# Attention scores: a side of 64 partitions for each head of a pair, and P.V in four steps

## What was changed

Head a of a pair gets partitions 64a to 64a + 63: 2 rows of shift, 9 of constants, 48 of products, 59 in all, in both stacks. The two heads' score matmuls thus use different halves of the partitions. The constant rows of the keys are made by small matmuls (pairs 0 and 1) or by GpSimd (the others) in place of ScalarE. The band tables have 64 rows for a head in two slots, in place of 96 rows in one. The bias table shares its zeroed zones, and no near bias is filled in. Both heads' scores of a unit are issued in one tick, their bands partly in the next; the lag of the exponentials goes from 6 ticks to 7, and P.V of the first three groups is four steps of 512 columns.

```diff
-SHIFT_LAG, LOADED_LAG, EXP_LAG = 2, 3, 6
+SHIFT_LAG, LOADED_LAG, EXP_LAG = 2, 3, 7
-FIRST_EXPS = (11, 13, 15, 17, 20, 22, 24, 27)
+FIRST_EXPS = (11, 13, 15, 17, 21, 23, 25, 29)
-PV_STEPS = ((0, 0, LEN),) + tuple((kb, half * HALF, (half + 1) * HALF) for kb in range(1, NB) for half in range(HALVES))
-PV_UNITS, LAST_PV_UNITS = (5, 6, 7, 8, 9, 10, 11), (6, 7, 8, 9)
+PV_STEPS = tuple((kb, 0, LEN) for kb in range(NB))
+PV_UNITS, LAST_PV_UNITS = (5, 7, 9, 11), (6, 7, 8, 9)
...
+            def k_control(p, bank):
+
+                pe.wait_ge(k_diag_ready, p + 1)
+                for a in range(2):
+                    mm = pe.matmul(bank[SIDE * a:SIDE * a + CHUNK, :], k_diag[:, p, SIDE * a:SIDE * a + CHUNK],
+                                   bits(slice(0, P), BC_KEYS, LEN), start=False, stop=True)
+                return mm
...
+                side = slice(SIDE * a, SIDE * a + ROWS)
                 for c in range(CHUNKS):
                     first = qb * P + c * CHUNK
                     mm = pe.matmul(ps_max[n % 2][c * CHUNK:(c + 1) * CHUNK, :],
-                                   q_stack[0:MAX_ROWS, 2 * p + a, first:first + CHUNK], k_stack[0:MAX_ROWS, p, :],
-                                   start=True, stop=True)
+                                   q_stack[side, p, first:first + CHUNK], k_stack[side, p, :], start=True, stop=True)
...
+                side = slice(SIDE * a, SIDE * a + ROWS)
                 for c in range(CHUNKS):
                     first = kb * P + c * CHUNK
-                    pe.matmul(ps_exp[e % 2][c * CHUNK:(c + 1) * CHUNK, a, :], k_stack[0:EXP_ROWS, p, first:first + CHUNK],
-                              q_stack[0:EXP_ROWS, 2 * p + a, :], start=True, stop=False)
-
+                    pe.matmul(ps_exp[e % 2][c * CHUNK:(c + 1) * CHUNK, a, :], k_stack[side, p, first:first + CHUNK],
+                              q_stack[side, p, :], start=True, stop=False)
+
+            def exp_band(e, a, slot):
...
                     mm = pe.matmul(ps_exp[e % 2][c * CHUNK:(c + 1) * CHUNK, a, kb * P:kb * P + width],
-                                   bits(slice(0, PARTS * CHUNK), BC_CHUNK, CHUNK), band, start=False, stop=True)
+                                   bits(side, BC_CHUNK, CHUNK), band, start=False, stop=slot == BAND_SLOTS - 1)
...
-                p = shift_pair_at(t)
-                if p is not None and p not in DIRECT_PAIRS:
-                    transpose_shift(p)
                 e = exp_unit_at(t)
-                if exp_unit_at(t - 1) is not None:
-                    exp_scores(exp_unit_at(t - 1), 1)
                 if e is not None:
                     exp_scores(e, 0)
+                    exp_scores(e, 1)
+                    exp_band(e, 0, 0)
+                e = exp_unit_at(t - 1)
+                if e is not None:
+                    exp_band(e, 0, 1)
+                    exp_band(e, 1, 0)
+                    exp_band(e, 1, 1).then_inc(exp_scored, 1)
...
+            for p in range(FIRST_PAIRS):
+                nc.gpsimd.tensor_scalar(k_diag[:, p, :], bits(slice(0, P), BC_IDENT, P), k_scale[:, p:p + 1], None,
+                                        ALU.mult).then_inc(k_diag_ready, 1)
```

More of the change, by code:

```diff
@@ L173, in bit_constants @@
     bits = np.zeros((P, BC_COLS), np.uint16)
-    for r in range(PARTS * CHUNK):
+    for r in range(P):
         bits[r, BC_CHUNK + r % CHUNK] = BF16_ONE
@@ L396, in max_tile, with zones @@
             return n // TILES, n % TILES // 2, n % 2
-        def near_columns(p):
-            return (bias_tab[:, 2 * p:2 * p + 2, 0:TAB_BAND],
-                    near_bias[:, 2 * p:2 * p + 2].unsqueeze(2).broadcast_to([P, 2, TAB_BAND]))
+        def zones(first, end):
+            return bass.AP(bias_tab, first * TAB_END, [[TABS, P], [TAB_END, end - first], [1, TAB_BAND]]).bitcast(F32)
         def half_blocks(half):
@@ L451, in write_image, with load_stacks @@
                 apart = slots[1] - slots[0] if len(slots) > 1 else 1
-                rows = image[t][first // HD:end // HD].rearrange("h (d s) t -> (h d) s t", s=SLOTS)
-                sp.dma_start(rows[:, slots[0]:slots[-1] + 1:apart, :],
+                rows = image[first // HD:end // HD].rearrange("h (d s) t l -> (h d) s t l", s=SLOTS)
+                sp.dma_start(rows[:, slots[0]:slots[-1] + 1:apart, t, :],
                              parts[first:end, t, part, :].unsqueeze(1).broadcast_to(
                                  [end - first, len(slots), LEN])).then_inc(written[t], 16)
[L457 to L461, removed]
+            def load_stacks(p):
+                sp.wait_ge(k_ctrl_ready, p - FIRST_PAIRS + 1)
                 for a in range(2):
-                    sp.dma_start(q_stack[QK_ROWS * a:QK_ROWS * (a + 1), 2 * p + a, :], image[0][2 * p + a]
+                    sp.dma_start(stack[SIDE * a + CTRL:SIDE * a + ROWS, :, p, :], image[2 * p + a]
                                  ).then_inc(stacks_loaded[p], 16)
@@ L467, in load_shift @@
                 sp.wait_ge(shift_copied, p - FIRST_LOADED + 1)
-                sp.dma_start(q_stack[SHIFT_ROW:SHIFT_ROW + SHIFTS, 2 * p:2 * p + 2, :],
-                             shift_rows[p % 2][:, :]).then_inc(shift_loaded[p % 2], 16)
+                for a in range(2):
+                    sp.dma_start(q_stack[SIDE * a:SIDE * a + SHIFTS, p, :],
+                                 shift_rows[p % 2][a * SHIFTS * NB:(a + 1) * SHIFTS * NB, :]
+                                 ).then_inc(shift_loaded[p % 2], 16)
             def pack_output(g):
@@ L503, in _ @@
             sp.wait_ge(band_stored, 16)
[L504 to L508, removed]
+            load_band(0, FIRST_PAIRS)
+            for t in (1, 0):
+                sp.wait_ge(next_image_written[t], 16 * PARTS)
+            load_stacks(FIRST_PAIRS)
             load_tab(FIRST_PAIRS)
-            load_k_stack(FIRST_PAIRS + 1)
-            load_q_stacks(FIRST_PAIRS + 1)
+            load_stacks(FIRST_PAIRS + 1)
             load_tab(FIRST_PAIRS + 1)
@@ L592, in transpose_shift_rows @@
                     pe.wait_ge(k_stacked, 2)
-                    pe.wait_ge(q_stacked, 4)
+                    pe.wait_ge(q_stacked, 1)
                 elif p == 1:
@@ L597, in transpose_shift_rows @@
                     pe.wait_ge(proj_bias_ready, 1)
[L598 to L601, removed]
+                for qb in range(NB):
+                    for a in range(2):
+                        mm = pe.matmul(direct_bank(p, a)[SIDE * a:SIDE * a + SHIFTS, qb * P:(qb + 1) * P],
+                                       shift_parts[p % 2][:, a, :, qb], bits(slice(0, P), BC_IDENT, P),
                                        start=True, stop=True)
-                    mm.then_inc(rows_transposed, 1)
+                        if qb == NB - 1:
+                            mm.then_inc(rows_transposed, 1)
             def transpose_shift(p):
@@ L638, in exp_scores @@
+            def exp_band(e, a, slot):
+                p, kb = e // NB, e % NB
+                if e == 0 and a == 0 and slot == 0:
+                    pe.wait_ge(band_loaded[0], 32 * PARTS)
+                    pe.wait_ge(band_zeroed, 2)
+                if e == FIRST_PAIRS * NB and a == 0 and slot == 0:
+                    pe.wait_ge(band_loaded[1], 32 * PARTS)
+                side = slice(SIDE * a, SIDE * (a + 1))
                 for c in range(CHUNKS):
                     width = min(BAND - (P - CHUNK) + c * CHUNK, LEN - kb * P)
-                    first = (2 * p + a) * BAND + BAND - 1 - (P - CHUNK - c * CHUNK)
@@ L641, in exp_scores @@
-                    band = bass.AP(band_tab, first, [[HEADS * BAND, PARTS * CHUNK], [-1, width]])
+                    last = BAND - 1 - (P - CHUNK - c * CHUNK)
+                    band = bass.AP(band_tab, SIDE * a * BAND_SLOTS * PAIRS * BAND + (slot * PAIRS + p) * BAND + last,
+                                   [[BAND_SLOTS * PAIRS * BAND, SIDE], [-1, width]])
                     mm = pe.matmul(ps_exp[e % 2][c * CHUNK:(c + 1) * CHUNK, a, kb * P:kb * P + width],
-                                   bits(slice(0, PARTS * CHUNK), BC_CHUNK, CHUNK), band, start=False, stop=True)
@@ L689, in _ @@
                       start=True, stop=True).then_inc(line_projected, 1)
-            pe.matmul(ps_exp[0][:, 1, 0:HEADS], onehot_sb[:, BAND_LINE - 1:BAND_LINE].broadcast_to([BUCKETS, P]),
-                      rb_sb[:, :], start=True, stop=True).then_inc(near_projected, 1)
+            for a in range(2):
+                mm = pe.matmul(ps_exp[0][:, 1, 0:PAIRS], onehot_sb[:, BAND_LINE + a * P:BAND_LINE + (a + 1) * P],
+                               rb_sb[:, a::2], start=a == 0, stop=a == 1)
+            mm.then_inc(const_projected, 1)
             keep_warm(ps_max[0][:, :], WARM_NORM)
@@ L708, in _ @@
                           start=True, stop=True).then_inc(qk_projected, 1)
-                if n == FIRST_Q_PIECES - 1:
-                    for a in range(2):
-                        mm = pe.matmul(ps_exp[1][0:EXP_ROWS, 0, 0:PAIRS],
```

(36 more changed lines are left out.)

279 lines of the change are left out of this document (133 added, 146 removed).

## The program it belongs to

```python
# x: (8, 512, 128); 16 heads of 8 dimensions; rel_bias: (32, 16)
def layer(x):
    h = layernorm(x)
    q, k, v = (heads(h @ w.T + b) for w, b in ((wq, bq), (wk, bk), (wv, bv)))
    scores = einsum('bhqd,bhkd->bhqk', q, k) / sqrt(8)
    attn = softmax(scores + rel_bias[bucket(key - query)])   # 0 ahead of the query
    x = x + einsum('bhqk,bhkd->bhqd', attn, v) @ wo.T + bo
    z = layernorm(x)
    z_before = z shifted by one token
    r = sigmoid(mix(z, z_before, mu_r) @ W_r.T)
    k = square(relu(mix(z, z_before, mu_k) @ W_k.T))
    return x + r * (k @ W_v.T)
```

## Where the time went without the edit

| | |
|---|---|
| time, median of 3 runs | 93.33 us (93.04 to 94.02) |
| span of the profiled execution, slowest core | 91.4 us (cores 89.8 to 91.4) |
| PE busy | 83.2 us (91%) |
| DVE busy | 69.7 us (76%) |
| ACT busy | 59.1 us (65%) |
| POOL busy | 28.6 us (31%) |
| granted TensorE clock | 0.992 to 1.000 of full speed |
| DVE ps_max L1043, first and last start | 15.9 and 64.7 us |
| chain that ended last, by engine | PE 58%, DVE 26%, DMA 4%, ACT 3% |

### One profiled run, no edit

The page is one execution under the profiler, slowest core; times in us unless marked ns, Lnnn a source line. Parts: engine busy times, 40 slices in busy tenths (PEclk is TensorE's granted clock), DMA queues, the critical chain, the costliest instruction groups (busy, mean ns, idle before and its releaser), DMA issues.

```text
span 91.4 us, 3015 instructions; the slowest of 8 cores (89.8 to 91.4 us)
## 1 busy us (share of the span) xinstructions
PE 83.2 (91%) x1224; PEld 47.9 (52%) x1224; DVE 69.7 (76%) x212; ACT 59.1 (65%) x92; POOL 28.6 (31%) x60
## 2 busy tenths in 40 slices
PE   5989899999999899999998999998999999999900
PEld 2233644445635334487534676444684798647800
DVE  4488098998599998989999989999656309884640
ACT  0476492466859998479895598976769940098500
POOL 7998968991071010045013110105100500000000
PEclk9999999999999999999999999999999999999999
DMA  2950855883699879540351460100100000000011
GB/s 52 188 116 10 79 153 121 56 171 78 51 157 318 164 166 227 91 81 22 89 46 27 91 45 8 25 11 5 25 11 0 7 0 0 0 0 0 7 57 61
DMA packets 8957, 6.44 MB, mean 70 GB/s; under 512 B 2829, under 2 KB 8846, under 8 KB 8942
## 3 DMA queue, kind: packets, MB, share of 16 engines
q1 hardware_dynamic: 8606, 6.03, 36.0%
q10 hardware_dynamic: 336, 0.20, 0.7%
HBM read 4.60 MB, written 1.48 MB: 67 GB/s over the span
## 4 chain that ended last, share of the span: by engine, by line
PE 58%; DVE 26%; DMA 4%; ACT 3%; issue 3%; POOL 0%; DVEq 0%; SPq 0%
DVE ps_max L1043 16%; PE ps_max L582 11%; PE ps_out L670 9%; PE ps_exp L635 8%; DMA rb_sb<-rel_bias 4%; PE ps_exp L642 3%; PE ps_max L543 3%; PE ps_exp L559 3%; ACT probs L849 2%; PE ps_max L809 2%; DVE maxes L1043 2%; PE ps_misc L670 2%; PE ps_out L762 2%; PE ps_max L679 2%; PE ps_exp L553 2%
## 5 line engine op out<-in xcount | busy, mean ns | idle before, releaser
L1043 DVE CUSTOM_DVE_ANT_0 ps_max<-ps_max,bias_tab 128x512 f32<-128x512 f32 x64 | 42.8, 712 | 3.3 <-PE ps_max L582 2.2
L849 ACT ACTIVATE probs<-ps_exp 128x1024 f32<-128x1024 f32 x32 | 32.5, 1024 | 9.5 <-PE ps_exp L642 9.2
L582 PE MATMUL ps_max<-k_stack,q_stack 96*32 96x512 bf16 x256 | 27.4, 384 | 1.3 <-DVE maxes L1043 1.0
L635 PE MATMUL ps_exp<-q_stack,k_stack 116*32 116x512 bf16 x256 | 26.7, 381 | 0.3 <-ACT probs L849 0.3
L642 PE MATMUL ps_exp<-band_tab,bc_bits 96*32 96x128 bf16 (+4 forms) x256 | 19.5, 240 | 0.0
L670 PE MATMUL ps_out<-probs,v_sb 128*32 128x256 f32 (+1 forms) x200 | 18.5, 404 | 0.0
L582 PEld LDWEIGHTS ps_max<-k_stack,q_stack 96*32 96x32 bf16 x256 | 7.7, 93 | 13.8 <-DVE maxes L1043 8.8
L642 PEld LDWEIGHTS ps_exp<-band_tab,bc_bits 96*32 96x32 bf16 x256 | 9.5, 97 | 3.4
L635 PEld LDWEIGHTS ps_exp<-q_stack,k_stack 116*32 116x32 bf16 x256 | 9.3, 95 | 3.5 <-ACT probs L849 1.3
L1244 POOL CAST shift_parts<-maxes 128x8 bf16<-128x8 f32 x8 | 1.5, 189 | 26.7 <-issue 16.1
L1043 DVE DVE_READ_ACCUMULATOR2_ANT maxes<- 128x1 f32 x64 | 9.0, 141 | 0.0
(11 more groups left out here) (143 smaller groups left out, 114.3 us busy)
## 6 DMA issues: line engine op xcount, KB each, us to landing
bias_tab<-bias_line_dram SPq DMA_DIRECT2D x8, 128.0 KB, 5.2
k_stack<-k_image SPq DMA_DIRECT2D x6, 96.0 KB, 3.2
q_stack<-q_image SPq DMA_DIRECT2D x12, 48.0 KB, 2.0
band_tab<-band_line_dram SPq DMA_DIRECT2D x3, 180.0 KB, 5.0
q_stack<-qconst SPq DMA_DIRECT2D x2, 144.0 KB
w_sb<-weights SPq DMA_DIRECT2D x2, 128.0 KB, 3.3
y<-y_sb SPq DMA_DIRECT2D x2, 128.0 KB, 2.2
k_image<-parts SPq DMA_DIRECT2D x1, 192.0 KB, 5.0
```

Source lines behind the costliest of these rows:

```text
L582: mm = pe.matmul(ps_max[n % 2][c * CHUNK:(c + 1) * CHUNK, :], q_stack[0:MAX_ROWS, 2 * p + a, first:first + CHUNK], k_stack[0:MAX_ROWS, p, ...
L635: pe.matmul(ps_exp[e % 2][c * CHUNK:(c + 1) * CHUNK, a, :], k_stack[0:EXP_ROWS, p, first:first + CHUNK], q_stack[0:EXP_ROWS, 2 * p + a, :] ...
L849: nc.scalar.activation(probs[g % 2][:, p % 2, :, kb, :], ps_exp[e % 2][:, :, :], ACT.Exp).then_inc(exped, 1)
L1043: nc.vector.tensor_tensor_reduce(ps_max[n % 2][:, :], ps_max[n % 2][:, :], window, 1.0, -3.0e38, ALU.add, ALU.max, maxes[p % 2][:, a, qb:q ...
```

## A guess before measuring

The prediction took VectorE and TensorE in lockstep, TensorE scoring only two tiles ahead, to bound the kernel from first maximum to last. Its terms, +0.3 - 0.8 + 0.2 - 0.7 = -1.0 us, gave 92.3 us, range 90.6 to 94.2.

## Measured

The kernel now needs 7.1% more time.

The changed kernel takes 100.56 us (median of 4 runs, 100.21 to 103.5) against 93.59 us for the kernel before: ratio 1.071, 95% interval 1.064 to 1.078. In some executions the cores of one die run longer at a lower granted clock; the ratios and their intervals leave these out (one of the four here), the medians and ranges do not, and a kernel with hardly any others has no ratio. The profiled execution spans 98.9 us on its slowest core (96.3 to 98.9), against 91.4 us.

What follows compares the result with a forecast made beforehand.

Steps and rivals of the forecast that it cites:

- control matmuls at the start: Start of the kernel: the control rows add two matmuls before the first tile, making it 0.3 us later.
- The middle gains nothing, perhaps loses 0.3 us.: Middle: 0.86 us P.V blocks overrun the two buffered tiles; four ticks cost 2.97 us against about 2.9; +0.2 in the sum.
- Fewer selections and shorter transposes give back about 0.8 us by the eleventh tile.: First tiles: less selection and transpose work wins back about 0.8 us by the eleventh tile; -0.8 in the sum.
- Up to 0.22 us per exponential unit.: Exponentials' score matmuls, between maxima: two heads of a pair share 0.22 us of TensorE time, which would shorten VectorE's waits.
- Cheaper scores remove the gaps, about 0.8 us: Tail: gaps between the eight last exponentials go, about 0.8 us; issue one tick later takes some back; -0.7 in the sum.
- The strongest way to the other side: Bands split later, six smaller transfers, pair-2 stacks queued behind: if 2 us late, exponentials and pair 2 stall, 94.4 us.

## Review

### Why the prediction was wrong

The forecast was 92.3 us, a gain of about 1 us; the kernel takes 100.56 us, a loss of 7.0 us. The sign was wrong.

**The main cause, the largest of three, is work on GpSimd that the prediction gave no term to.** Its sum was +0.3 for control matmuls at the start, -0.8 for fewer selections, +0.2 for the middle and -0.7 for the tail; work of GpSimd stood beside it as a risk only. The new layout needs key constants made by GpSimd: a chain of small operations and 1.2 us of diagonals that now come ahead of the split of the bands (begun at 11.89 in place of 7.05 us), and four fills of key constants, 1.6 us each, that come ahead of the split of pair 1's maxima. Two waits follow. SyncE, which issues the transfers in order, stands 3.7 to 4.6 us at the band split, and TensorE stands up to 1.7 us at pair 1's transposes. VectorE's maxima, numbered as tiles 0 to 63, show what that costs. With P.V's steps as before the change, tile 8 to 40 takes 26.6 to 27.1 us against 24.1, about 2.6 us more. With the fills spread over the pairs and SyncE's writes of the query and key images issued ahead of its wait as well, four cores took 24.0 us, all of that loss gone; three took 24.6 to 24.7 and one 27.2. Spreading or moving the fills without the change of SyncE's order made the kernel no faster. The other way round, holding only the band split back in the kernel before took it from 93.16 to 98.15 us. All eight cores then wait 0.9 to 2.5 us for the rows of the softmax shift, which SyncE loads, and on four the clock falls to half.

**"The middle gains nothing, perhaps loses 0.3 us."** The change issues P.V, the product of the probabilities with the values, in whole blocks of 512 columns. The step was right in kind, such blocks make VectorE wait, and wrong in size. Four ticks (one tile each) were put at 2.97 us; after the change they take 3.29 us (tile starts at 42.01 and 45.30), against 2.9 before. The bias bands' matmuls of that tick were put at 0.1 us; from the maximum's matmuls to P.V it is 0.38 us, the maximum's own 0.22 in it. The block was put at 0.86 us and holds TensorE for 1.00. Nor did the sum follow the step: 2.97 in place of 2.9 us is 0.8 us over twelve blocks, and the sum has 0.2. With P.V back in seven pieces the changed kernel took 97.81 us (ratio 1.049 in place of 1.071), so the blocks cost 2.1 us; alone in the kernel before they cost 2.4 us (95.55 against 93.11). The trace of before had such a block with its wait of 0.40 us. The kernel before has three of them and the changed one twelve, so nine more cost at most 3.6 us by that row: the size of the loss could have been read off.

**"Fewer selections and shorter transposes give back about 0.8 us by the eleventh tile."** The first tiles were to gain 0.8 us and lose 0.3 us to two control matmuls. From tile 0 to tile 11 the kernel took 9.1 us before and 10.3 us after on the slowest cores. The missing term is what TensorE pays when it goes from matmuls on 64 partitions to matmuls on 128: 0.1 us each way, twice in each of the first ticks. The Trainium skill, TensorEngine Tiling (Array Packing), Key Properties, says that a change of the tiling mode drains TensorE; the trace agrees, with the step from a maximum to a selection (on 128 rows) 0.32 us when the maximum is on 64 rows and 0.23 us when it is on 96. In the kernel before, narrowing only the maxima from 96 to 64 rows took tile 0 to 8 from 6.0 to 7.3 us and the kernel from 93.58 to 103.0 us. The changed kernel needs 7.6 us there on its slowest core, so at most some 0.3 us are left to the control matmuls and the packing of the selections.

**"Up to 0.22 us per exponential unit."** TensorE does get that time back where the two heads of a pair share it. Twelve score matmuls of 512 columns and four bands pass in 0.39 us, and the score matmuls of the exponentials fell from 26.7 to 19.1 us of busy time. The Trainium skill, TensorE: Matmul & The Clock Gate, Why this matters for your kernels, has matmuls on distinct row groups run concurrently, with starts at most 4 ns apart; the trace agrees, with the maximum's at 44.85 us and the other head's at 44.86. But the kernel could hardly use it: with P.V in seven pieces, tile 40 to 63 takes 18.7 us against 18.8. VectorE's pace of 0.65 us a tile leaves little to win there, and a P.V block holds TensorE 1.00 us in place of 0.86 in the new layout, which fits a change of rows ahead of it; how the two share is not measured.

**"Cheaper scores remove the gaps, about 0.8 us", in the tail.** From the start of the last tile to the end of P.V it takes 11.45 us, 0.35 longer. The four steps alone made it 11.5 us in the kernel before, and with seven pieces in the changed kernel it is 11.3, so the cheaper scores gave nothing back there. Why the gaps stay was not tested.

**The strongest way to the other side** was named rightly: bands split later on GpSimd, transfers queued behind. It was priced at 94.4 us, 2.1 over the forecast; in the changed kernel this way cost about 2.6 us, and alone in the kernel before 5.0, as half clock came with the waits. The larger fault is that it was taken for a chance where it could be read: in the trace of before the chain on GpSimd took 3.1 us (12.40 to 15.5 us), and the new kernel's program runs it ahead of the bands.

The three measured terms are 2.6, 2.1 and 1.3 to 1.6 us, 6.0 to 6.3 of the 7.0. Beside them the slowest core starts its first tile 1.5 us later, at 17.4 us, and wins 1.1 us behind P.V; neither was tested. The late starts go with slow matmuls on TensorE: in both kernels the late cores are those on which six matmuls of the warm-up take 2.77 us in place of 1.48, and those that start at 17.1 us or later in the changed kernel are slow in the four projection matmuls as well (1.9 to 2.05 us in place of 1.10). Why the change makes that stretch longer stays open.

The half clock has no fixed price. With the bands held back in the kernel before, two cores waited 2.2 us alike, and the one that ran 3.4 us at half clock took 1.4 us longer for tile 24 to 40 (15.6 against 14.2). With matmuls of zeros added to the changed kernel the clock stayed at 0.996 to 1.000, but the kernel took 101.57 us. That prices the clock and the added matmuls together.

### What to carry to other kernels

Before a layout that frees the busiest engine is taken, follow the work that it moves onto an idle one up to the queues that wait for it: GpSimd was 31% busy in the kernel before, but SyncE and TensorE waited in order for what came behind its new work. Count the changes between matmuls on 64 and on 128 partitions as matmul time, and use one row mode for neighbours or group them. Where an engine with two buffers paces the kernel, keep each piece of the other engine's work well below what two buffers cover (1.30 us here, for all of a tick's work); two pieces of some 0.43 us did better than one of 0.86, by 2.1 and 2.4 us of the whole.

### What the hardware showed

- A change of rows costs TensorE about 0.1 us each way: 0.32 against 0.23 us for the same four matmuls of 512 columns. Narrowing the maxima from 96 to 64 rows made the kernel before 9.4 us slower. From 96 to 128 rows the step stayed at 0.23 us.
- The loss from a late transfer can be larger than the delay: 4 us on GpSimd ahead of the band split made 5.0 us in the kernel before. During a wait of 2.48 us the granted clock fell to 0.50 (1.2 GHz), and that core's tiles 24 to 40 took 17.4 us in place of 12.1. On another core a wait of 2.23 us left the clock at 1.00.
- A half clock is not always a loss. In the changed kernel with P.V in seven pieces, spread fills and the image writes issued early, core 5 ran at a granted 0.62 from 32 to 36 us and needed 24.0 us for tiles 8 to 40, where the kernel before needed 24.1 at 1.00.
- The same six matmuls at the start take 1.48 us on some cores and 2.77 on others of one execution, in both kernels, and the cores divide into early and late first tiles by it.
